# Attention block with experts: the first unit's shift rows, key and value loads, and the last key chunk

### What is the reference?

```python
def _L0_attn_ref(x, Wq, Wk, Wv, Wo, ...):       # H = 16 heads, hd = 32, two maps a head
    q = rope((x @ Wq).reshape(b, s, 2 * H, hd)).transpose(0, 2, 1, 3) * hd ** -0.5
    k = rope((x @ Wk).reshape(b, s, 2 * H, hd)).transpose(0, 2, 1, 3)
    v = (x @ Wv).reshape(b, s, H, 2 * hd).transpose(0, 2, 1, 3)
    probs = softmax(einsum('bhqd,bhkd->bhqk', q, k)).reshape(b, H, 2, s, s)
    w = probs[:, :, 0] - lam * probs[:, :, 1]
    attn = einsum('bhqk,bhkd->bhqd', w, v)
    attn = attn * rsqrt(mean(attn * attn, -1) + EPS) * subln_g * (1 - LAMBDA_INIT)
    return attn.transpose(0, 2, 1, 3).reshape(b, s, 1024) @ Wo

x = x + _L0_attn_ref(_layernorm(x), ...)        # x is 4 x 4096 x 1024
x = x + _L0_ffn_ref(_layernorm(x), ...)         # gate, top 2 of 8, experts 0 and 1: silu(x @ w.T + b)
```

### What was edited?

Five things change, all between the last key chunk of the prologue and the first steps of unit 0. The last key chunk (quarter 0, chunk 7) is rotated and squared by VectorE in `last_keys`, and no longer by GpSimd, which still stores it. The shift rows of unit 0 are written into `Qb[0]` by VectorE in `first_shifts`, from a transposed copy of the shifts; the other units still take them through `mrow` and `M_s`. `Kb[0]` and `Vb[0]` of the first unit are loaded in two parts each: chunks 0 to 6, and chunk 7. SyncE loads the first unit's queries ahead of them. The second quarter of `wk` is loaded by GpSimd ahead of the last key chunk's store, where it stood behind `store_row(0)`. TensorE's waits count accordingly.

```diff
--- before.py
+++ after.py
@@ -335,6 +335,7 @@
     s_kld = [sem(f"s_kld{i}") for i in range(3)]
     s_qld = [sem(f"s_qld{i}") for i in range(3)]
     s_vld = [sem(f"s_vld{i}") for i in range(2)]
+    s_q0 = sem("s_q0")
     s_smm = sem("s_smm")
     s_se = sem("s_se")
     s_satt = sem("s_satt")
@@ -523,8 +524,6 @@
             ks = key_seq(u, m)
             p = unit(u)[0]
             q, b = p // 2, ks % 3
-            if ks == 0:
-                sp.wait_ge(s_kz, 1)
             for i in range(2):
                 if stored_all("k", q, i) > 0:
                     sp.wait_ge(s_kst[q][i], stored_all("k", q, i))
@@ -588,7 +587,25 @@
                 r = c * 512 + t * 128
                 sp.dma_start(out=x1[t][:, :], in_=x_d[r:r + 128, :]).then_inc(s_x1l[t], 16)
 
-        for u in range(NU):
+        def load_first():
+            load_queries(0)
+            sp.wait_ge(s_kz, 1)
+            early = 7 * 512
+            for f, n in ((slice(0, early), 1), (slice(early, S), 0)):
+                for i in range(2):
+                    sp.wait_ge(s_kst[0][i], stored_all("k", 0, i) - 32 * n * (i == ROT[("k", 0, 7)] % 2))
+                for hd in range(2):
+                    for e in range(2):
+                        r = 64 * hd + 16 * e
+                        sp.dma_start(out=Kb[0][r:r + 16, f],
+                                     in_=K_s[0, e, 32 * hd:32 * hd + 16, f]).then_inc(s_kld[0], 16)
+                for i in range(2):
+                    sp.wait_ge(s_vst[0][i], 128 - 16 * n)
+                sp.dma_start(out=Vb[0][:, f], in_=V_s[0, :, f]).then_inc(s_vld[0], 16)
+            load_keys(0, 1)
+
+        load_first()
+        for u in range(1, NU):
             new = FRESH[u]
             if new:
                 load_keys(u, 0)
@@ -686,8 +703,10 @@
             p = i % 2
             ks = key_seq(u, m)
             if j == 0:
-                te.wait_ge(s_kld[ks % 3], 64 * (ks // 3 + 1))
-                te.wait_ge(s_qld[u % 3], 192 * (u // 3 + 1))
+                te.wait_ge(s_kld[ks % 3], 64 * (ks // 3 + 1 + (ks % 3 == 0)))
+                te.wait_ge(s_qld[u % 3], 192 * (u // 3 + 1) - 64 * (u % 3 == 0))
+                if i == 0:
+                    te.wait_ge(s_q0, 1)
             if i >= 2:
                 te.wait_ge(s_se, i - 1)
             for hd in range(2):
@@ -703,7 +722,7 @@
             n, j = k // NT, k % NT
             vs, p0 = value_seq(n // 2), k % RING * 1024
             if j == 0:
-                te.wait_ge(s_vld[vs % 2], 16 * (vs // 2 + 1))
+                te.wait_ge(s_vld[vs % 2], 16 * (vs // 2 + 1 + (vs % 2 == 0)))
                 if n >= 1:
                     te.wait_ge(s_xy, n)
             te.wait_ge(s_se, k + 1)
@@ -939,6 +958,35 @@
             ve.tensor_scalar(mrow[:, :], ones8[:, :], mx[0:8, 15:16], -1.0, op0=ALU.mult,
                              op1=ALU.mult).then_inc(s_mr, 1)
 
+        def last_keys():
+
+            r = ROT[("k", 0, 7)]
+            b = r % 2
+            sq = (sqA, sqB)[square_set(0, 1)[0]][3]
+            ve.wait_ge(s_kst[0][b], stored_all("k", 0, b) - 32)
+            ve.wait_ge(s_sqv, r)
+            ve.wait_ge(s_pe, USE[("k", 0, 7, 1)] + 1)
+            ve.tensor_tensor(Est[b][:, :], tec[:, :], tos[:, :], op=ALU.subtract).then_inc(s_re, 1)
+            ve.tensor_tensor(Ost[b][:, :], tes[:, :], toc[:, :], op=ALU.add).then_inc(s_rt, 1)
+            ve.wait_ge(s_re, r + 1)
+            ve.tensor_tensor(sqe[:, :], Est[b][:, :], Est[b][:, :], op=ALU.mult)
+            ve.wait_ge(s_rt, r + 1)
+            ve.tensor_tensor(sqo[:, :], Ost[b][:, :], Ost[b][:, :], op=ALU.mult).then_inc(s_sqt, 1)
+            ve.wait_ge(s_sqt, r + 1)
+            ve.tensor_tensor(sq[:, :], sqe[:, :], sqo[:, :], op=ALU.add).then_inc(s_sqv, 1)
+
+        def first_shifts():
+
+            ve.wait_ge(s_ms, 1)
+            ve.wait_ge(s_kz, 1)
+            step(ve.transpose(zt[0:32, 0:32], mx[:, 15:16].to_broadcast([32, 32])))
+            for m in range(2):
+                for hd in range(2):
+                    m8 = 2 * hd + m
+                    i = ve.tensor_scalar(Qb[0][m][64 * hd + 32:64 * hd + 33, :], ones8[0:1, :],
+                                         zt[0:1, m8:m8 + 1], -1.0, op0=ALU.mult, op1=ALU.mult)
+            i.then_inc(s_q0, 1)
+
         for t in range(3):
             stats(t)
         shift(0)
@@ -957,6 +1005,8 @@
             if part == 0:
                 rotate(("k", 0, c, 0))
                 rotate(("k", 0, c, 1))
+                if c == 7:
+                    last_keys()
             elif part == 1 and c < 4:
                 rotate(("q", 0, c, 0))
                 rotate(("q", 0, c, 1))
@@ -967,6 +1017,7 @@
                 largest(0, 2)
         largest(0, 1)
         shift_product()
+        first_shifts()
         shift_row(0)
 
         def take_sums(n):
@@ -1377,11 +1428,13 @@
             r = ROT[(kind, q, c)]
             b = r % 2
             done = (s_kst if kind == "k" else s_qst)[q][b]
-            gp.wait_ge(s_pe, USE[(kind, q, c, 1)] + 1)
-            if stored[b] is not None:
-                gp.wait_ge(stored[b][0], stored[b][1])
-            gp.tensor_tensor(Est[b][:, :], tec[:, :], tos[:, :], op=ALU.subtract).then_inc(s_re, 1)
-            gp.tensor_tensor(Ost[b][:, :], tes[:, :], toc[:, :], op=ALU.add).then_inc(s_rt, 1)
+            here = (kind, q, c) != ("k", 0, 7)
+            if here:
+                gp.wait_ge(s_pe, USE[(kind, q, c, 1)] + 1)
+                if stored[b] is not None:
+                    gp.wait_ge(stored[b][0], stored[b][1])
+                gp.tensor_tensor(Est[b][:, :], tec[:, :], tos[:, :], op=ALU.subtract).then_inc(s_re, 1)
+                gp.tensor_tensor(Ost[b][:, :], tes[:, :], toc[:, :], op=ALU.add).then_inc(s_rt, 1)
             gp.wait_ge(s_re, r + 1)
             gp.wait_ge(s_rt, r + 1)
             dram = K_s if kind == "k" else Q_s
@@ -1390,6 +1443,9 @@
                              ).then_inc(done, 16)
             n = stored[b][1] if stored[b] is not None and stored[b][0] is done else 0
             stored[b] = (done, n + 32)
+            if not here:
+                gp.wait_ge(s_sqv, r + 1)
+                return
             ev = 2 if kind == "q" else c // 4
             if c % 4 == 0 and square_set(q, ev)[1]:
                 gp.wait_ge(s_pu, USE[square_set(q, ev)[1]] + 1)
@@ -1412,13 +1468,15 @@
             gp.dma_start(out=M_s[q, :, :], in_=mrow[:, :]).then_inc(s_mst, 16)
 
         for c in range(NCH):
+            if c == 7:
+                load_weight("k", 1)
             rotate("k", 0, c)
             if c < 4:
                 rotate("q", 0, c)
             store_values(0, 2 * c)
             store_values(0, 2 * c + 1)
         store_row(0)
-        for kind in "kqv":
+        for kind in "qv":
             load_weight(kind, 1)
 
         def store_unit(u):
```

### What does the profiler show before the change?

How to read it: one execution, slowest core, us unless ns; L and a number is a source line. 1 busy time by engine, 2 the same in 40 slices (tenths; PEclk the granted TensorE clock), 3 DMA queues, 4 the chain that set the end, 5 groups by cost and what they waited for, 6 DMA issues and landing times.

```text
span 2230.5 us, 64401 instructions; the slowest of 8 cores (2214.1 to 2230.5 us)
## 1 busy us (share of the span) xinstructions
PE 1990.6 (89%) x23498; PEld 819.8 (37%) x23728; DVE 874.7 (39%) x1847; ACT 2067.5 (93%) x2342; POOL 452.5 (20%) x510
## 2 busy tenths in 40 slices
PE   4868999999999999999888889998899898998977
PEld 2542333443334433344333333433234333342334
DVE  5742344333443344443222224334343323433345
ACT  4538999999999999999999999999999999999964
POOL 5862443114541144431100000100000000000000
PEclk9877999999999999999999999999999999999998
DMA  9533112011112121222562132112411113211021
GB/s 248 169 93 50 42 38 49 23 47 47 45 33 44 34 52 28 63 63 63 97 122 44 44 100 44 24 34 63 119 38 39 44 32 119 45 44 44 3 94 38
DMA packets 59401, 137.46 MB, mean 62 GB/s; under 512 B 13008, under 2 KB 33776, under 8 KB 52960
## 3 DMA queue, kind: packets, MB, share of 16 engines
q1 hardware_dynamic: 32160, 88.30, 16.1%
q0 software_dynamic: 26944, 45.04, 8.6%
HBM read 112.41 MB, written 33.46 MB: 65 GB/s over the span
## 4 chain that ended last, share of the span: by engine, by line
ACT 50%; PE 31%; issue 11%; POOL 3%; DVE 3%; DMA 2%; ACTq 1%; SPq 0%; DVEq 0%; POOLq 0%
ACT pt L1304 48%; PE psS L697 10%; PE psX L713 6%; PE psZ L730 4%; PE psP L639 3%; PE psP L631 1%; PE psP L743 1%; PE psP L768 1%; PE psP L780 1%; DMA xb<-x 1%; ACT zb L1283 1%; DMA wk_s<-wk 1%; PE pn L780 1%; POOL Est L1383 1%; POOL Ost L1384 0%
## 5 line engine op out<-in xcount | busy, mean ns | idle before, releaser
L1304 ACT ACTIVATE pt<-psS 128x1024 bf16<-128x1024 f32 x2048 | 1922.3, 1034 | 39.7 <-PE psS L697 31.8
L697 PE MATMUL psS<-Qb,Kb 64*64 64x512 bf16 x8192 | 842.6, 398 | 133.9 <-ACT pt L1304 105.7
L713 PE MATMUL psX<-pt,Vb 64*64 64x512 bf16 x4096 | 603.8, 381 | 0.3 <-ACT pt L1304 0.2
L713 PE MATMUL psY<-pt,Vb 64*64 64x512 bf16 x4096 | 597.2, 381 | 0.2 <-issue 0.2
L697 PEld LDWEIGHTS psS<-Qb,Kb 64*64 64x64 bf16 x8192 | 267.5, 104 | 841.3 <-issue 820.2
L730 PE MATMUL psZ<-pt,ones_s 128*32 128x512 bf16 x4096 | 319.3, 389 | 0.5 <-ACT pt L1304 0.5
L713 PEld LDWEIGHTS psX<-pt,Vb 64*64 64x64 bf16 x4096 | 246.0, 106 | 95.1 <-issue 10.1
L713 PEld LDWEIGHTS psY<-pt,Vb 64*64 64x64 bf16 x4096 | 224.1, 106 | 0.6 <-issue 0.6
L1427 POOL DMA_DIRECT2D attn_s<-anbuf x31 | 17.3, 559 | 758.2 <-DVE anbuf L1031 693.2
L1383 POOL TENSOR_TENSOR Est<-tec,tos 128x512 bf16<-128x512 f32 x48 | 62.9, 1311 | 325.2 <-DVE toc L910 324.1
L639 PE MATMUL psP<-hT,wk_s 128*128 128x512 bf16 x355 | 110.2, 408 | 16.8 <-issue 10.7
(11 more groups left out here) (200 smaller groups left out, 1701.6 us busy)
## 6 DMA issues: line engine op xcount, KB each, us to landing
Kb<-K_s SPq DMA_DIRECT2D x192, 128.0 KB, 4.2
Vb<-V_s SPq DMA_DIRECT2D x24, 1024.0 KB, 6.1
xb<-x SPq DMA_DIRECT2D x32, 512.0 KB, 5.3
V_s<-vst POOLq DMA_DIRECT2D x64, 128.0 KB, 2.3
x<-x SPq DMA_DIRECT2D x16, 512.0 KB, 8.0
out<-zb POOLq DMA_DIRECT2D x12, 512.0 KB, 11.1
K_s<-Est POOLq DMA_DIRECT2D x32, 128.0 KB, 2.2
K_s<-Ost POOLq DMA_DIRECT2D x32, 128.0 KB, 2.2
```

The source lines that it names most:

```text
L697: mm = te.matmul(psS[kh * 64:kh * 64 + 64, p * 1024 + hd * 512:p * 1024 + hd * 512 + 512], Kb[ks % 3][r:r + 64, k0:k0 + 64], Qb[u % 3][m][ ...
L713: mm = te.matmul(bank[hd * 64:hd * 64 + 64, :], Vb[vs % 2][r:r + 64, j * 128 + hd * 64:j * 128 + hd * 64 + 64], pt[r:r + 64, p0 + hd * 512 ...
L1304: sc.activation(pt[:, r * 1024:r * 1024 + 1024], psS[:, p * 1024:p * 1024 + 1024], AF.Exp, scale=SCALE).then_inc(s_se, 1)
```

### How long did it take before?

| what | value |
|---|---|
| median of 3 runs | 2223.82 us (2222.15 to 2331.7) |
| the profiled execution's own time | 2232.03 us |
| span of its slowest core (core 6) | 2230.5 us; all cores 2214.1 to 2230.5 us |
| ScalarE busy | 2067.5 us, 93% of the span |
| TensorE matmuls busy | 1990.6 us, 89% of the span |
| VectorE busy, GpSimd busy | 874.7 us (39%), 452.5 us (20%) |
| chain that ended last, by engine | ScalarE 50%, TensorE 31%, issue 11%, GpSimd 3%, VectorE 3%, DMA 2% |

### What happened to the run time?

Change in run time: -0.3%.

The changed kernel takes 2216.36 us (median of 9 runs, 2214.0 to 2218.87) against 2223.82 us before; the ratio is 0.997, with a 95% interval of 0.9959 to 0.998. That is 7.5 us faster, about half of the 14 us forecast, and inside 2% either way. Some runs, such as the 2331.7 us of the table before, fell into a slower state with a lower granted clock and are left out of the ratio. Averaged over the eight cores of the runs that the ratios use, a core's span fell from 2219 to 2211.0 us.

The account below looks back on a forecast made before the run. Bound: TensorE idle, waiting for data until 172.17 us, with ScalarE and TensorE back to back behind it. Sum: 2223.8 less 15.5 for the earlier side part, plus 1.5 given back to the clock, about 2210 us; range 2203 to 2220.

Parts of the forecast that it names:

- VectorE's rotation and squares: Last key chunk: five VectorE passes of at most 0.68 us and gaps, about 3.5 us; squares 4.1 us sooner.
- The rows were put at 9.3: Unit 0's shift rows in the query buffer at about 153, against a first score tile at 166.20: 13 us.
- The weight was no longer waited for: Second key weight, issued at about 144.4, lands between 150 and 160; side part at 155.5 if it is there.
- the sum: Whole kernel: 2223.8 - 15.5 + 1.5, about 2210 us.
- main term: TensorE's side part: resuming at 156 to 157 instead of 172.17 gives 15 to 16 us.
- The late key part should land by about 153 too: Last key chunk's load into the key buffer, before the first score tile: landing by about 153, like the shift rows.
- The clock term: From 172 us: if the 0.80 clock ends at the same moment, 16 us more run slower, about 3 us lost.
- The way to a slower result: After TensorE's shorter pause: 0.80 kept some 160 us more, 2 x 15 us lost, 2238 us; slower 0.02.

### Why the prediction failed, and what of it was right

Times here are counted from the end of VectorE's last product for the last key chunk (zero), as means over the eight cores of one profiled execution, unless one core is named.

**The main cause.** The kernel is 7.5 us faster because the first score tile no longer waits for the shift rows' way through DRAM, and the first side part (the projection that needs the second key weight) no longer for its weight: it followed the first score tile after 5.6 us before and follows it after 2.6 now. It is not 14 us faster because the change also puts 512 KB of weight and 896 KB of early values into the same 10 us in which the last key chunk must be stored and read back. The transfer engines are full for much of it, and the small late key part is held: its store takes 7.8 us instead of 2.3, its load back 3.7 (median of four pieces) where 2.1 is enough without the two. On the changed kernel the rows of shifts stood at 9.7 on the slowest core, and the first score tile came at 19.5 on that core (16.5 on average). With the weight load put back and the values loaded in one piece, the tile came at 10.2, and its wait ended with VectorE's row write: these two transfers, and neither the store nor the reload itself, held it. (On the slowest core the last piece of the load back, 6.2 us, was issued 0.3 us after the early values had landed, and ran beside the next two weights, which GpSimd had issued at 11.2 and 12.1.)

**What was right.** Point by point: VectorE's rotation and squares were put at about 3.5 us and took 2.6. The rows were put at 9.3 and stood at 9.6 to 11.7. The weight was no longer waited for. The score tile had waited until 22.2 and the side part until 27.8 before; after, they came at 16.5 and 19.0. That the 2216.4 us lie inside the range of 2203 to 2220 is owed to its width, and not to the sum, whose main term was off by nearly half.

**The step that failed.** "The late key part should land by about 153 too", that is at zero plus 9.3, was one sentence with no row behind it; in the kernel before, such stores had landed after 2.2 us and whole key loads after 3 to 4.7. In the changed kernel the late keys landed at 16.1 on average, and the score tile followed at 16.5: the store, issued at 2.5, took 7.8 us, the four issues of the load 1.3 us, and its last piece 4.5. The sum counted what the moved loads would free, and not what they would delay where they went. So of the 15.5 us that the side part was to gain, 8.7 came. How much of the rest the time would have kept isn't shown: with an eighth of the weight the side part came 3.8 us sooner, and a core's mean span was 1.0 us shorter.

**It is not the order alone.** The key store does wait behind the weight: with the weight put back it landed in 2.8 us and the score tile came at 12.0. But with the weight issued right behind the key store, the store landed in 3.5 us and the tile still came at 16.4, because the four small key loads now took 7.9 us instead of 3.7. The wait moved from the store, in GpSimd's queue, to the load, in SyncE's. With only an eighth of the weight transferred, everything else the same, the tile came at 12.7 and the side part at 15.3. "DMA: Bandwidth & Descriptors" of the Trainium skill, section "Queues, rings and completion order", says that each transfer engine turns, packet by packet, between the queues that have work, and (of the queues of SyncE and ScalarE) that it takes the descriptors of a ring in order, though a later one may finish its write first. The traces agree as far as they go: of the two key stores behind the weight in GpSimd's queue the second landed 0.8 to 2.7 us after it on all eight cores, the first up to 1.7 us ahead of it on three, and the load in the other queue was slowed by it.

**A mark the prediction left out.** Behind the side part TensorE needs the values, and a core's time is that mark plus about 2049 us. Before it stood at 29.5, after at 21.5: 8.0 us, close to the 7.5 us measured. The prediction ended its sum at the side part. Before, no core waited for the values; now TensorE stood 1.2 to 2.2 us ahead of that product on three of the eight (cores 0, 1 and 5) and began it 0.2 us behind the landing of the late 128 KB. That takes 0.7 us from the 8.7. With the values in one piece the first value product came at 19.1 and not at 21.5, all of it because the score tile came 2.4 us sooner; so cutting the load in two brought no gain in this stretch.

**The parts don't add up singly.** The kernel before with the early weight as its only change took 1.0003 (0.9992 to 1.0015) of its time: the score tile slipped from 22.2 to 26.0. The next weight took the freed place beside the values, which were also issued 1.9 us later and landed 5.0 us later, and the shift rows stood behind them. The early weight pays here only together with the rest of the change.

**The clock term was misread.** The prediction gave 1.5 us back for a stretch at a granted clock of 0.80 after the hand-over. That clock was seen on two of the eight cores in one execution, the core of the page among them; the other six ran there at 0.98 to 1.00 before the change, and all eight at 1.00 after it. The way to a slower result, that a shorter pause would keep the low clock, wasn't seen. In the two profiled executions about 1.2 of the first value product's 8.0 us went again on the way to the end (2047.9 us on the six cores before, 2049.1 after). Part may be TensorE's start at half clock: the granted clock went from 0.50 (1.2 GHz) to 1.00 (2.4 GHz) 2.0 us after the first value product before (those six cores), and 3.3 us after it now. At half rate those 1.3 us are some 0.6 us, an estimate; the rest isn't settled. Over all the runs that the ratios use the loss isn't seen: a core's mean span fell by the full 8 us, from 2219 to 2211.0.

### What carries over to other kernels?

When a load is moved ahead, look at the DMA share of the stretch it moves into, and at the small transfers that the next stage waits for: with the weight issued right behind the key store, four 16 KB loads took 7.9 us beside 1.4 MB, where 2.1 us were enough without them, and the other order of weight and store had only put the wait elsewhere. A gain at the first tiles is also to be checked in the time: of the last 3 us gained there, a core's mean span showed 1. Before summing a gain, list all waits of the first tiles of the next stage (here keys, rows, weight and values), since the last of them sets the time. And read a clock level on several cores before a term is built on it.

### What did the hardware show unexpectedly?

A 512 KB weight load in GpSimd's queue and the 1 MB value load in SyncE's, issued close together, were not served half and half: which of them landed first went with a small shift between the issues. (Sizes are those written; the weight is read as 32-bit numbers, 1 MB, and written as 16-bit ones.) In the kernel before, the values were issued 0.3 to 0.8 us behind the key weight on all eight cores and landed in 6.0 to 7.6 us, while the weight took 12.7 to 15.2. In the kernel before with the early weight alone, the same two queues met with the query weight and the values. On core 2 the values were issued 0.87 us behind it:

```profile
Vb<-V_s SPq DMA_DIRECT2D x1, 1024.0 KB, 6.1
wq_s<-wq POOLq DMA_DIRECT2D x1, 512.0 KB, 12.7
```

On core 3, with 1.50 us between the issues, it was 12.6 and 8.5, the other way round. On the four cores with 1.3 to 2.0 us between the issues the values took 11.4 to 12.6 us and the weight 8.4 to 8.6; on the other four, with 0.8 to 1.2 us, the values 6.1 to 10.1 and the weight 10.5 to 14.9. So some half a microsecond in the issue went with about 5 us of landing. A rival reading stands beside it: 0.9 us behind that weight GpSimd issued the next one. In the kernel before, the values were issued ahead of that next weight on all eight cores; with the early weight alone they were ahead of it on the two cores that had them after 6.1 and 6.8 us, within 0.3 us behind it on two (8.3 and 10.1), and 0.4 to 1.1 us behind it on the four that had them after 11.4 to 12.6. Which of the two issues counts, and why, wasn't tried. The turning between queues that the Trainium skill states ("DMA: Bandwidth & Descriptors", "Queues, rings and completion order") doesn't by itself say which lands first.
